# Attention with later copies and projections, unread matmuls at stage borders, split operands in the gelu mixture

## The diff under test

`warm` issues matmuls whose result nobody reads. They stand at the start and the end of every stage but the LSTM's end, and around each mixture's first router. In the attention ScalarE copies heads 2 and 3 during the next block, and TensorE's order is rewritten. The gelu mixture takes the split operands. The LSTM's last selection runs over 128 rows, all but 16 of them zero.

```diff
+def warm(pe, res, bank, times):
+    for _ in range(times):
+        pe.matmul(bank[:, :], res["ident"][:, :], res["tri"][:, :], start=True, stop=True)
...
+                warm(pe, res, bank[7], 3)      (graph convolution, start; 2 at its end)
+                warm(pe, res, H[0], 5)         (each mixture, start; 2 at its end)
...
                 def front(b, q):               (mixture, TensorE)
                     fr.tensor(pe, b, q)
+                    warm(pe, res, H[0], 1)
                     ro.tensor_logits(pe, fr, b, q)
+                    warm(pe, res, H[0], 7)
...
+                warm(pe, res, bank[7], 5)      (graph attention; 2 at its end)
+                warm(pe, res, ZT, 3)           (diffusion; 2 at its end)
+                warm(pe, res, bank[0], 6)      (long LSTM)
+                warm(pe, res, G[0][0], 5)      (window LSTMs; 2 at its end)
+                warm(pe, res, S[0], 5)         (attention; 2 at its end)
...
-        last, lastT = sb("last", [P, B]), Halves(ctx, nc, "l_lastT", [B, D])
-        pick = ctx.enter_context(nc.sbuf_tensor("l_pick", [B, B], F32R))
+        last, lastT = sb("last", [P, P]), Halves(ctx, nc, "l_lastT", [P, D])
+        pick = ctx.enter_context(nc.sbuf_tensor("l_pick", [P, B], F32R))
...
-                        pe.matmul(o, pick[:, b:b + 1].broadcast_to([B, P]),
-                                  part[:, :].unsqueeze(1).broadcast_to([B, T, D]),
+                        pe.matmul(o, pick[:, b:b + 1].broadcast_to([P, P]),
+                                  part[:, :].unsqueeze(1).broadcast_to([P, T, D]),
...
+                g_.memset(last[:, :], 0.0)
+                g_.tensor_copy(pick[:, :], res["ident"][:, 0:B]).then_inc(const_set, 1)
...
-                        if nxt and u == 3:
-                            project(*nxt, 4)
                         if b is not None and u + 1 < U:
                             scores(b, q, u + 1)
-                        if nxt and u == 2:
-                            if prev:
-                                pe.wait_ge(x1_ready.sem, x1_ready.done(prev[0]))
-                            project(*nxt, 2)
                         if b is not None:
                             turn(b, q, u, 0)
                             turn(b, q, u, 1)
...
+                        if nxt and u == 3:
+                            project(*nxt, 4)
+                        if u == 0 and prev:
+                            attend(*prev, U - 1)
+                        if u > 1 and b is not None:
+                            attend(b, q, u - 1)
                         if nxt and u == 2:
-                            project(*nxt, 3)
+                            if prev:
+                                pe.wait_ge(x1_ready.sem, x1_ready.done(prev[0]))
+                            project(*nxt, 2)
                         if nxt and u == 3:
                             scores(*nxt, 0)
-                        if u == 0 and prev:
-                            attend(*prev, U - 1)
-                        elif u and b is not None:
-                            attend(b, q, u - 1)
                         if b is not None:
                             turn(b, q, u, 2)
+                            if u == 1:
+                                attend(b, q, 0)
                             turn(b, q, u, 3)
                         if nxt and u == 0:
                             project(*nxt, 0)
+                        if nxt and u == 2:
+                            project(*nxt, 3)
...
+                def last_copy(b, q, u, prev, hd):
+                    if u:
+                        copy(b, q, u - 1, hd)
+                    elif prev:
+                        copy(*prev, U - 1, hd)
...
                         exp(b, q, u, 0)
+                        last_copy(b, q, u, prev, 2)
                         exp(b, q, u, 1)
+                        last_copy(b, q, u, prev, 3)
...
                         copy(b, q, u, 1)
-                        copy(b, q, u, 2)
-                        copy(b, q, u, 3)
...
+                            mask(b, q, u + 1, (2, 3))
+                            peak(b, q, u + 1)
                             if nxt and u == 2:
                                 rotate(*nxt, 2)
-                            mask(b, q, u + 1, (2, 3))
-                            peak(b, q, u + 1)
...
-                            [P], ACT.Gelu, "probs", (ALU.max, 1e-12), None, True, True, halves=False)
+                            [P], ACT.Gelu, "probs", (ALU.max, 1e-12), None, True, True)
```

More of the change, by code:

```diff
@@ L389, in _ @@
             def _(pe):
+                warm(pe, res, bank[7], 3)
                 def front(b, q):
@@ L425, in _ @@
                 run_front_and_main(pe, front, main)
+                warm(pe, res, bank[7], 2)
             @block.scalar
@@ L677, in _ @@
             def _(pe):
+                warm(pe, res, H[0], 5)
                 def up(b, q, e, chunks=range(C)):
@@ L752, in _ @@
                 run_front_and_main(pe, front, main)
+                warm(pe, res, H[0], 2)
             @block.scalar
@@ L947, in _ @@
             def _(pe):
+                warm(pe, res, bank[7], 5)
                 def project(b, q):
@@ L1204, in _ @@
             def _(pe):
+                warm(pe, res, ZT, 3)
                 def turn_z(b, q):
@@ L1344, in _ @@
                 run_front_and_main(pe, front, main)
+                warm(pe, res, ZT, 2)
             @block.scalar
@@ L1661, in _ @@
             def _(pe):
+                warm(pe, res, bank[0], 6)
                 def gate(par, n, c0, c1):
@@ L1753, in _ @@
                 pe.wait_ge(last_ready, 1)
-                pe.transpose(TR[0:B, 0:P], last[:, :], res["ident"][:, :]).then_inc(last_turned, 1)
+                pe.transpose(TR[:, 0:P], last[:, :], res["ident"][:, :]).then_inc(last_turned, 1)
                 pe.wait_ge(sums, SUMS * NCH)
@@ L1807, in _ @@
                 a.wait_ge(last_turned, 1)
-                a.activation(lastT.high[:, :], TR[0:B, 0:P], ACT.Copy).then_inc(lastT_high_set, 1)
+                a.activation(lastT.high[:, :], TR[:, 0:P], ACT.Copy).then_inc(lastT_high_set, 1)
             @block.vector
@@ L1922, in _ @@
                 v.wait_ge(sums, SUMS * (NCH - 1) + 5)
-                v.tensor_scalar(last[:, :], inc[:, :, CHUNK - 1], bw_half[:, 0:1], None, ALU.mult)\
+                v.tensor_scalar(last[:, 0:B], inc[:, :, CHUNK - 1], bw_half[:, 0:1], None, ALU.mult)\
                     .then_inc(last_ready, 1)
@@ L1926, in _ @@
                 v.wait_ge(lastT_high_set, 1)
-                v.tensor_tensor(lastT.low[:, :], TR[0:B, 0:P], lastT.high[:, :], ALU.subtract)\
+                v.tensor_tensor(lastT.low[:, :], TR[:, 0:P], lastT.high[:, :], ALU.subtract)\
                     .then_inc(lastT_ready, 1)
@@ L1952, in _ @@
                 g_.memset(keep[:, :, 0:1], 0.0).then_inc(const_set, 1)
-                g_.tensor_copy(pick[:, :], res["ident"][0:B, 0:B]).then_inc(const_set, 1)
+                g_.memset(last[:, :], 0.0)
+                g_.tensor_copy(pick[:, :], res["ident"][:, 0:B]).then_inc(const_set, 1)
                 g_.tensor_copy(wrep[:, :, :], res["W_linT"][:, :].unsqueeze(2).broadcast_to([P, 2, P]))\
@@ L2009, in _ @@
             def _(pe):
+                warm(pe, res, G[0][0], 5)
                 def lin(j, q, k):
@@ L2083, in _ @@
                 run_pairs(pe, front, main)
+                warm(pe, res, G[0][0], 2)
             @block.scalar
@@ L2269, in _ @@
             def _(pe):
+                warm(pe, res, S[0], 5)
                 def turn_h(b, q):
@@ L2388, in main @@
                             project(*nxt, 0)
+                        if nxt and u == 2:
+                            project(*nxt, 3)
                 run(pe, front, main)
+                warm(pe, res, S[0], 2)
             @block.scalar
@@ L2431, in main @@
                         if b is None:
+                            if u == 0:
+                                copy(*prev, U - 1, 2)
+                                copy(*prev, U - 1, 3)
                             if u == 1:
```

## What the kernel has to compute

```python
x = x + gnn(layernorm(x))            # L0: graph convolution with adj (512 x 512)
x = x + moe(layernorm(x))            # L0: 8 experts, relu, hidden 256, top 2
x = x + graph_attention(layernorm(x))            # L1
h = gelu(tokens @ w1[e] + b1[e]); y = h @ w2[e] + b2[e]; out += combine[:, e:e+1] * y   # L1: 8 experts, hidden 128, top 2
x = x + diffusion(layernorm(x))      # L2: 8 Euler steps
x = x + lstm_attention(layernorm(x)) # L2: 512 steps; 2*lstm_out + prefix*fw + suffix*bw
x = x + window_lstms(layernorm(x))   # L3: two graph layers, LSTMs over windows of 1 to 4
# L3: causal attention, 4 heads of 32, rotary q and k, softmax; then 8 gated silu experts, hidden 341
scores = where(causal, q @ k.T / sqrt(32), -1e30); y = softmax(scores) @ v; x = x + y @ wo.T
x = x + moe(rmsnorm(x))
```

## The kernel as it stood

| what | value |
|---|---|
| time, median of 3 runs | 4528.52 us (4526.73 to 4529.14) |
| profiled execution: its time, its span | 4528.67 us, 4526.9 us |
| TensorE matmuls, busy | 4186.8 us (92%) |
| VectorE, ScalarE, GpSimd, busy | 2355.9 us (52%), 1973.2 us (44%), 308.5 us (7%) |
| mean granted TensorE clock | 0.976 |
| 1000 to 1250 us, in the gelu mixture: TensorE idle before a second product, for ScalarE's gelu | 10.6 us |
| 3225 to 3525 us, in the attention: ScalarE waiting for turned probabilities | 93.8 us |
| the same stretch: VectorE waiting for scores | 84.6 us |

### Profiler output for the unedited kernel

One profiled execution on the slowest core, in us unless ns is written; L12 is line 12 of the kernel. 1 busy time (PEld: TensorE's weight loads), 2 busy tenths in 40 slices (PEclk: granted clock), 3 DMA queues, 4 the chain that ended last, 5 costly groups with the idle time before them and its releaser, 6 DMA issues. The chain is left out here.

```text
span 4526.9 us, 82549 instructions
## 1 busy us (share of the span) xinstructions
PE 4186.8 (92%) x28035; PEld 3482.1 (77%) x28035; DVE 2355.9 (52%) x9020; ACT 1973.2 (44%) x6195; POOL 308.5 (7%) x514
## 2 busy tenths in 40 slices
PE   8899998888999999999999989998877699999999
PEld 5688885556668889999999967666444488888888
DVE  3355546867753334444444445555555555555555
ACT  1144443434422235555555536555666533333332
POOL 1000000011100000000000000000222100000000
PEclk9999999989999999999999989999899999999999
DMA  5000000000000000000000000000000000000000
GB/s 160 0 1 0 0 1 0 0 1 0 0 1 0 0 1 1 2 2 1 2 1 2 2 1 0 0 0 1 1 0 0 1 6 5 5 5 5 3 5 8
DMA packets 31665, 25.03 MB, mean 6 GB/s; under 512 B 4250, under 2 KB 28882, under 8 KB 30932
## 3 DMA queue, kind: packets, MB, share of 16 engines
q1 hardware_dynamic: 30052, 20.94, 1.5%
q10 hardware_dynamic: 1392, 1.38, 0.1%
HBM read 18.12 MB, written 4.19 MB: 5 GB/s over the span
## 5 line engine op out<-in xcount | busy, mean ns | idle before, releaser
L706 PEld LDWEIGHTS psum<-r_L_W,m_hF 128*128 128x128 f32 (+1 forms) x6144 | 764.8, 192 | 111.1 <-issue 47.3
L706 PE MATMUL psum<-r_L_W,m_hF 128*128 128x128 f32 (+1 forms) x6144 | 776.1, 276 | 12.3 <-ACT m_hF L767 12.3
L1687 PE MATMUL psum<-l_hz,r_W_hhT 128*128 128x16 f32 (+2 forms) x4096 | 572.5, 274 | 0.1
L1687 PEld LDWEIGHTS psum<-l_hz,r_W_hhT 128*128 128x128 f32 x4096 | 515.2, 190 | 4.0 <-DVE l_hz L1905 0.4
L762 ACT ACTIVATE m_gate<-psum 128x512 f32<-128x512 f32 (+1 forms) x384 | 229.4, 597 | 618.8 <-PE psum L193 617.3
L865 DVE SCALAR_TENSOR_TENSOR m_acc<-psum,m_c,m_acc 128x128 f32<-128x128 f32 x1344 | 378.5, 345 | 178.7 <-PE psum L706 172.1
L193 PE MATMUL psum<-m_z_high,m_W_high 128*128 128x512 f32 (+1 forms) x1024 | 437.7, 427 | 29.6 <-DVE m_W_low L833 15.1
L811 DVE TENSOR_TENSOR m_hF<-psum,m_gate 128x512 f32<-128x512 f32 (+1 forms) x384 | 262.5, 689 | 388.3 <-ACT m_gate L762 385.0
L193 PE MATMUL psum<-m_z_high,m_W_low 128*128 128x512 f32 (+1 forms) x1024 | 405.8, 396 | 0.0
L193 PE MATMUL psum<-m_z_low,m_W_high 128*128 128x512 f32 (+1 forms) x1024 | 405.5, 396 | 0.0
L767 ACT ACTIVATE m_hF<-psum,r_L_b 128x512 f32<-128x512 f32 x384 | 252.0, 687 | 336.9 <-PE psum L193 213.9
(11 more groups left out here) (341 smaller groups left out, 7184.3 us busy)
## 6 DMA issues: line engine op xcount, KB each, us to landing
r_X<-in_x SPq DMA_DIRECT2D x16, 256.0 KB, 4.1
out_x<-r_X SPq DMA_DIRECT2D x16, 256.0 KB, 2.2
r_L_W<-in_L_w1T SPq DMA_DIRECT2D x1, 1364.0 KB
r_L_W<-in_L_w3T SPq DMA_DIRECT2D x1, 1364.0 KB
r_adj_t<-in_adj_t ACTq DMA_DIRECT2D x1, 1024.0 KB, 6.0
r_L_W<-in_L_w2T SPq DMA_DIRECT2D x8, 128.0 KB
r_WihT<-in_WihT SPq DMA_DIRECT2D x1, 1024.0 KB
r_WhhT<-in_WhhT SPq DMA_DIRECT2D x1, 1024.0 KB
```

What stands on the lines that cost most here:

```text
L706: ins = pe.matmul(Y[e % 2][:, t * P:(t + 1) * P], hF[e % 2 * C + j][0:size, t * P:(t + 1) * P], w["W2"][0:size, e, j, :], start=(j == 0), ...
L1687: return pe.matmul(gate(par, n, c0, c0 + wide), res["W_hhT"][:, ORDER[n] * D:(ORDER[n] + 1) * D], hz[:, t % 2, h0:h0 + wide], start=False, ...
```

## On the chip

New time over old: 0.9958, so close to no change.

The changed kernel took 4507.36 us (median of 5 runs, 4505.24 to 4517.57) against 4527.74 us before: a ratio of 0.9958, with a 95% interval of 0.9943 to 0.9972. It is faster by about 20 us, where 80 us were forecast. The profiled execution of the changed kernel took 4517.57 us, the slowest of the five; its span is 4515.8 us.

A forecast was written before the change was run, and what follows sets the result against it. No engine full in the attention (waits, a serial chain), TensorE 89% busy in the gelu mixture, clock 0.50 at borders; 30 + 18 + 14 + 24 = 86 us, some taken off for overlap, gave 4448 us, range 4402 to 4494.

The forecast's parts named there:

- Attention: Attention stage: turns and an attend fill TensorE's 2.17 us wait before the wk projection; 2 us a batch, about 30 us.
- Split operands in the gelu mixture: Gelu mixture's first products: 0.5 us instead of 1.03; with VectorE's added split 1.2 us a batch, 18 us in all.
- Borders: Eight other stage borders at clock 0.50: unread matmuls give about 3 us each where TensorE is late, 24 us.
- LSTM's end: End of the long LSTM: full-height products keep the clock up, VectorE's adds still fit, and 14 us go.

## Afterwards

### Why the prediction was wrong: the attention

The forecast was 4448 us, 4402 to 4494; measured were 4507.36 us, faster by about 20 us (ratio 0.9958, 0.9943 to 0.9972) instead of 80. The main cause is the attention: its new order shortens nothing on the chain that bounds a batch, and it lowers TensorE's clock. With the attention's order put back and the rest of the change kept, the kernel took 4490.13 us in a series in which the kernel before takes 4521.84, so the rest of the change is worth about 32 us and the reordering costs 11 to 13 of them. With one unread matmul in each of the two gaps that the new order leaves, it took 4487.13 us: more work, and the whole loss gone.

**Attention, forecast 30 us faster, measured 11 to 13 us slower (22.6 us in the profile).** The step said that filling TensorE's wait of 2.17 us before the wk projection, with turns that must be done anyway, saves 2 us a batch, while it also said that the projection can't start earlier and that its chain stays serial. The second half was right and made the first wrong. A batch is bounded by a chain that runs from the output's residual add through the k projection, its two rotations, GpSimd's sum for k and the next scores, and by its order back through masks and exponentials to the next residual add. From the residual add to the next scores it took 8.27 us before and 8.27 after. In a batch's third score block the wait of ScalarE for turned probabilities fell from 4.97 to 0.95 us, and a wait of 1.59 us for peaks (the row maxima that the exponentials need) took its place; batches in which the clock stayed up took 24.8 us before and 25.0 after. In both kernels GpSimd takes k only behind a power, an inverse root for the normalisation of a later batch, about 2 us after k's parts are ready. Moving only GpSimd's sum for k ahead of that power took a batch to 23.4 us and the kernel to 4469.49 us, which shows that k lies on that chain; the way back through masks and exponentials was not tried by itself. The step also took a batch for 24.4 us; the trace before has 24.8, and 25.9 where the clock falls.

What was not forecast at all is the clock. TensorE, its work now earlier, has two gaps of 1.45 and 1.41 us close together, with 1.5 us of work between them, part of it scores over 32 rows. Around them, mostly as the second opened, the granted clock fell to 0.50, the lower of its two levels, in 10 of 13 batches, and such a batch took 2.4 us more. Before, the clock fell at the one wait for the residual add, in six of 13 batches, for 1.1 us each; it stood at 0.50 for half as long there. Ten falls at about 2.4 us against six at 1.1 are 17 of the profile's 22.6 us; the first batch, 2.8 us later, and small shifts make up the rest. The Trainium skill, "TensorE: Matmul & The Clock Gate", section "HAM oscillation — how this bites in real kernels", describes a loop that waits for a DMA in every turn and starts every next turn at the low clock. The trace agrees that the price comes back turn by turn, with 0.50 from about 3250.4 to 3257.3 us and again a batch later; but here no DMA wait was needed, two waits of under 1.5 us for other engines were enough.

**Split operands in the gelu mixture, forecast 18 us, measured 8.9.** The mechanism held and the size was too large. The term that was mis-sized is the first product: three half products were priced at 0.5 us against 1.03 for the float32 product, by taking everything else off a batch of the relu mixture, at the price that it has in the gelu mixture. From start to start the trace has 0.78 us against 0.86, and a whole expert at 1.59 us instead of 1.75: 1.3 us over the eight of a batch, and not 4. TensorE's busy time a batch agrees: about 17.6 us before (178.2 of 200 us busy, 19.8 us a batch), 16.4 after (170.8 of 200, 19.2). Of that, 0.7 us came back as waits for the routing weights, the gelu and the turned input, which together rose from 2.1 to 2.8 us a batch, and VectorE's share rose from about 15.2 to 15.7 us. About 0.6 us a batch is left. The Trainium skill, "FP8 and Floating Point Precision", section "TensorE Precision Notes", says that true float32 makes four passes through the array; one pass less of four would be an estimate of 2.1 us a batch, and the trace shows 1.2 to 1.3.

**Borders, forecast 24 us, measured about 11.** The step took three microseconds from each of eight borders where TensorE is the late one, and no row had priced that. Without any unread matmul the stages outside the attention took about 9 us more in sum: 4.3 in the gelu mixture and 1.9 to 2.4 in each of graph convolution, relu mixture, graph attention and silu mixture; at the diffusion and both LSTMs nothing was gained. With the attention's old order kept, the unread matmuls at its start gave 2 us more. The clock did rise: in the relu mixture's first 20 us (213 to 233 us) it went from 0.50 to 1.00. But TensorE had been busy for only 7.75 of those 20 us before, so it was the late one in part of them at most, and the stage became 1.7 us shorter. The unread matmuls at a stage's end also stand ahead of its barrier: the first statistics of the long LSTM wait 2.16 us there instead of 1.20. In the LSTMs the clock still came down a few us into the stage (0.50 from 1624 us in the long one), and at the attention's beginning it stood at 0.50 for 24 us instead of 31.

**LSTM's end, forecast 14 us, measured 16.** This step held. Over 16 rows TensorE was busy all the time and the clock stood at 0.50; over 128 rows, 112 of them zeros, it stands at 1.00, and TensorE feeds VectorE an add every 0.79 us instead of 1.88. In the kernel without unread matmuls, where nothing else in that stage is changed, the long LSTM took 980.4 us against 996.8.

### What to carry to other kernels

A wait on an engine is worth filling only if the work behind it then ends earlier; follow the wait's own chain round one turn of the loop before counting it, and look for the link that stands behind something that isn't part of it, as k did behind a power here. When TensorE's work is packed tighter, ask where the gaps gather, because a gap can cost the clock of the work behind it. A low clock at a stage's border costs little where TensorE is mostly idle there: look at its busy time before pricing it. Products over few rows that run back to back are worth trying at full height when the clock is at its lower level there, as at the LSTM's end here.

### What was not expected of the hardware

Two gaps of 1.45 and 1.41 us, each too short to look like much, went with a fall of the clock in 10 of 13 batches, and the same two gaps, within 0.1 us, left it at 1.00 in the other three; one unread matmul in each gap (1.12 and 1.02 us) held it at 1.00 in the first twelve batches. TensorE at 4.00 of 4 us busy, at the LSTM's end before, had the lower clock nevertheless, as long as its large products ran over 16 rows. And the kernel's time seems to follow how many batches fall: without unread matmuls ten runs gathered in two groups about 10 us apart, the upper one with a mean granted clock of 0.971 to 0.973, the lower one with 0.975. Four falls at 2.4 us would make that difference, but no run of the lower group was profiled, and what decides between the groups was not tried.
